# One block for the experts and the stage between two layers, with folds beside the last down product, spread routing and packed table chunks

## The chip, the cores and the metric

The kernel runs on one Trainium2 chip, on all 8 of its cores at once. Each core works on its own data, and no core waits for another. The metric is the device time in microseconds of the slowest core, as the median over runs.

Five engines of a core work side by side, each through its own queue in order: TensorE (matrix products into PSUM), VectorE, ScalarE, GpSimd, and SyncE, which here only issues transfers. Where one needs what another makes, it waits on a semaphore.

## What is computed

The input x is (4, 512, 256): four sequences of 512 rows. There are two layers, each a residual around an attention times a gated feed-forward part:

```python
x = L0_attn_x
xn = _layernorm(x, axis=-1)
s = _L0_attn_ref(xn, ...)            # 16 heads, low-rank q and kv, rope, causal softmax
g = _silu(_L0_ffn_ref(xn, ...))      # 7 routed experts, top 2, and a shared one
x = x + s * g
xn = _layernorm(x, axis=-1)
s = _L1_attn_ref(xn, ...)            # 16 heads, ranks 192 and 64 with rmsnorm, rope
g = _silu(_L1_ffn_ref(xn, ...))      # three weights of 688 x 256 read from a table of 16
x = x + s * g
```

The first feed-forward part adds a bias to the gates, takes the best two of seven experts, a softmax over these, and for each expert `u = xt @ Wup + bup`, `g = silu(u @ Wgate + bgate) * u`, `g @ Wdown + bdown`. The second has no stored weights: `w = lut[idx]` with 4-bit indices, for gate, up (688 x 256) and down (256 x 688).

## The kernel before

A pair of cores shares one sequence. Both compute the first layer for all 512 columns; in the second each takes two of the four tiles of 128 columns for its queries (OWN is 256) and all columns for its keys. Everything is held transposed, with the 256 features as DC = 2 chunks of 128 partitions. Products that must be accurate are three matmuls, high by high, high by low and low by high (`matmul3`), so that each operand is split by ScalarE (high part) and VectorE or GpSimd (low part).

The stages follow each other in one program. Each stage is a block: a queue for every engine, written out by hand. A block ends in a barrier of all engines with the clearing of its semaphores (L109 to L112 in the profile). They are:

- `heads` of layer 0 with an opening (`start`): layer norm, latents, then 16 heads in pairs p. Even heads have e = 0, odd ones e = 1. For each head TensorE makes scores by four tiles of queries, VectorE takes the negated row maximum (`maxes`, L1020), ScalarE the exponential with row sums (`exps`, L938), TensorE transposes the probabilities two heads later and multiplies by the values. `turns` on VectorE (L1005 to L1008) rotates the queries and keys of the next pair; `Folds` multiplies two stored weights of a pair into one ("fold") and splits it.
- `experts`: first the attention's output product, then 8 experts as a pipeline up, gate, down on TensorE, ScalarE, VectorE and GpSimd, with the weights split on the way. The down product of an expert is accumulated in `down_ps`. At the end SiLU (L1333), the product with the attention (L1392) and the residual (L1395) give the new X, in halves of 256 columns.
- `between`: layer norm of X, latent queries and keys of layer 1, rms norms, and the folds of all 8 pairs. SyncE loads folds 4 to 7 as buffers come free; the first four and the small tables have been loaded during the experts. TensorE's order is mean, fold 0, variance, folds 1 and 2, keys, own queries, folds 3 and 4, sums of squares, folds 5 and 6, transposed values, fold 7.
- `heads` of layer 1: the same loop with two query tiles per head (TILES = 2), `turns` with its last add on VectorE (L1014).
- `finish`: gate, up and down products of the second feed-forward part over 6 tiles of 128 of the 768 padded inner rows, the output product, the gate and the sum.

Router (`Router`): a chain of small VectorE operations on 128x32 values, each waiting for the one before. `vector_pick` stands in the first layer's heads behind the last maximum of heads 0 and 1, `vector_logits` of head 2, `vector_probs` of head 5.

Table weights ("chunks"): the 4608 columns of the second feed-forward weights are made in 16 chunks of 288 columns beside the other work: chunks 0 to 5 in the first heads, 6 to 8 in the experts, 9 in `between`, 10 to 15 in the second heads. For one chunk VectorE prepares bit masks (`lut_prepare`, L278, L279, four of L285), GpSimd makes 8 leaves of 288 columns (L294; in the second layer ScalarE makes four of them, L303), and VectorE selects among them by predicated copies (`lut_select`, L318): the first level as two pieces of 128x576, then one of 576 and one of 288. ScalarE and GpSimd write the high and low part (L329, L337). The padded columns of the last chunk are set to zero by one more predicated copy (L322). In the second layer `turns(p)` begins with the first piece of a chunk of two pairs ago, and the second piece stands behind the last maximum of the even head:

```python
def turns(p):
    if layer == 1 and p - 2 in chunk_of:
        lut_select(nc, dve, g, lut, chunk_of[p - 2], FIRST_HALF)
...
if e == 0 and p + 1 < PAIRS:
    turns(p + 1)
maxes(h, TILES - 1)
```

## Time and profile before

| | us |
|---|---|
| median of three runs | 424.85 (423.82 to 426.55) |
| the profiled execution | 424.79 |
| span of its slowest core, first to last instruction | 423.0 |
| spans of the 8 cores | 418.8 to 423.0 |
| TensorE, VectorE, ScalarE, GpSimd busy | 338.7, 298.2, 224.3, 176.5 |
| mean granted TensorE clock, by core | 0.922 to 0.933 |

All rows are of the slowest core, core 5. A time in brackets behind an instruction is the engine's idle time before it and what ended it. The duration of an instruction overlaps with the next by its latency, so a chain is read from start to start. Granted clock 1.00 means TensorE at 2.4 GHz, 0.50 at 1.2 GHz.

### The profile page before, as it was taken

The page shows a single profiled execution, that of the slowest core. Times are in us where ns is not written, and L with a number is a line of the kernel's source. Part 1 is how long each engine was busy: PE and PEld are TensorE (multiplying, and loading weights), DVE is VectorE, ACT ScalarE, POOL GpSimd, SP SyncE. Part 2 cuts the span into 40 slices and gives each one's busy share as a digit, 9 for nine tenths or more (in the row PEclk, how much of TensorE's full clock was granted, in tenths as well). Part 3 has the DMA queues.
Part 4 walks back from the last instruction along what each step waited for, and adds up shares of the span by engine and source line. Part 5 has one row for each costly group of instructions (what it writes and reads, how often), then busy time and mean ns, then how long its engine had stood idle before and what let it go on. Part 6 is the DMA issues. An engine that isn't in the chain of part 4 may idle for free. (4 is left out here: it accounts for less than half of the span.)

```text
span 423.0 us, 5950 instructions; the slowest of 8 cores (418.8 to 423.0 us)
## 1 busy us (share of the span) xinstructions
PE 338.7 (80%) x1772; PEld 240.2 (57%) x1772; DVE 298.2 (70%) x639; ACT 224.3 (53%) x570; POOL 176.5 (42%) x202
## 2 busy tenths in 40 slices
PE   5776959989889777999996978597778866667795
PEld 3553636556566443777774746465556544444595
DVE  2778885998888882029989888599546787777231
ACT  2733545665855654346272725344627666776430
POOL 1085234568778831429595941313002222324100
PEclk9989799999899979899999998778969999998899
DMA  7521003304331110414628150045000101000000
GB/s 198 142 64 44 19 2 101 88 3 102 83 107 40 41 35 6 134 68 149 222 78 239 40 187 7 2 121 191 2 0 7 34 17 30 13 24 17 11 1 25
DMA packets 17128, 28.48 MB, mean 67 GB/s; under 512 B 3172, under 2 KB 9664, under 8 KB 16968
## 3 DMA queue, kind: packets, MB, share of 16 engines
q1 hardware_dynamic: 15080, 26.04, 20.7%
q10 hardware_dynamic: 2016, 2.07, 1.8%
q8 instruction: 14, 0.23, 0.2%
q14 instruction: 18, 0.15, 0.1%
HBM read 27.78 MB, written 0.32 MB: 66 GB/s over the span
## 5 line engine op out<-in xcount | busy, mean ns | idle before, releaser
L294 POOL TENSOR_SCALAR all_lut_leaf<-all_lut_bit,all_lut_steps,all_lut_table 128x288 f32<-128x288 int32 x104 | 65.3, 642 | 47.7 <-DVE all_lut_bits L285 47.0
L938 ACT ACTIVATE hd_probs<-hd_s_ps,hd_negmax 128x128 f32<-128x128 f32 (+2 forms) x96 | 51.7, 544 | 58.2 <-DVE hd_negmax L1020 57.7
L318 DVE COPY_PREDICATED all_lut_leaf<-all_lut_bits,all_lut_leaf 128x576 f32<-128x576 uint8 x64 | 59.2, 944 | 17.4 <-ACT all_lut_leaf L303 10.8
L873 PE MATMUL hd_t_ps<-all_identity,hd_probs 128*128 128x128 f32 x256 | 41.7, 288 | 12.9 <-ACT hd_probsT L947 12.6
L1020 DVE TENSOR_REDUCE hd_negmax<-hd_s_ps 128x1 f32<-128x128 f32 (+2 forms) x96 | 44.6, 500 | 8.7 <-PE hd_s_ps L854 5.9
L873 PEld LDWEIGHTS hd_t_ps<-all_identity,hd_probs 128*128 128x128 f32 x256 | 30.0, 147 | 28.2 <-issue 22.1
L337 POOL TENSOR_TENSOR all_lut_weights_lo<-all_lut_leaf,all_lut_weights_hi 128x288 fp32r<-128x288 f32 x16 | 13.3, 833 | 71.0 <-ACT all_lut_weights_hi L329 71.0
L947 ACT ACTIVATE hd_probsT<-hd_t_ps 128x128 f32<-128x128 f32 (+1 forms) x64 | 25.4, 432 | 22.3 <-PE hd_t_ps L873 22.3
L852 PE MATMUL hd_s_ps<-at0i_KE,hd_QE 128*128 128x128 f32 (+3 forms) x64 | 27.3, 541 | 6.1 <-ACT hd_probs L938 3.2
L1111 POOL TENSOR_TENSOR head_outputs<-head_outputs_unsplit,head_outputs 128x512 fp32r<-128x512 f32 (+1 forms) x14 | 15.0, 1072 | 23.0 <-ACT head_outputs L953 22.7
L852 PE MATMUL hd_s_ps<-at0i_KO,hd_QO 128*128 128x128 f32 (+3 forms) x64 | 22.1, 455 | 2.6 <-ACT hd_probs L938 2.6
L1342 DVE SCALAR_TENSOR_TENSOR moe_UL<-moe_up_ps,moe_b_up,moe_UH 128x512 fp32r<-128x512 f32 x16 | 11.2, 741 | 18.4 <-ACT moe_UH L1294 18.4
L852 PE MATMUL hd_s_ps<-at_KE,hd_QE 128*128 128x256 f32 (+1 forms) x32 | 14.1, 523 | 11.8 <-ACT hd_probs L938 9.6
L881 PE MATMUL hd_o_ps<-hd_probsT,at0i_V 128*64 128x512 f32 (+3 forms) x128 | 21.1, 477 | 1.4 <-ACT hd_probsT L947 1.4
L852 PE MATMUL hd_s_ps<-at_KO,hd_QO 128*128 128x256 f32 (+1 forms) x32 | 14.8, 548 | 9.1 <-ACT hd_probs L938 9.1
L1307 ACT ACTIVATE moe_GH<-moe_G 128x512 fp32r<-128x512 f32 x16 | 9.6, 634 | 21.3 <-DVE moe_G L1366 21.3
L1107 POOL TENSOR_TENSOR hd_QE<-all_gate,hd_RS 64x512 f32<-64x512 f32 x7 | 11.0, 1568 | 20.2 <-DVE hd_RS L1008 19.4
L938 ACT ACTIVATION_READ_ACCUMULATOR hd_probs<-hd_s_ps,hd_negmax 128x1 f32 x96 | 19.1, 199 | 0.0
L78 PE MATMUL moe_down_ps<-moe_GH,moe_hi_down 128*128 128x512 f32 x32 | 13.0, 406 | 6.8 <-DVE moe_GL L1371 6.8
L852 PEld LDWEIGHTS hd_s_ps<-at0i_KE,hd_QE 128*128 128x128 f32 x64 | 13.1, 243 | 9.2 <-issue 7.8
L881 PEld LDWEIGHTS hd_o_ps<-hd_probsT,at0i_V 128*64 128x64 f32 x128 | 9.1, 147 | 14.1 <-issue 11.1
L1212 POOL TENSOR_TENSOR moe_lo_up<-at_moe_raw_up,moe_hi_up 128x512 fp32r<-128x512 f32 x8 | 10.3, 1283 | 15.9 <-ACT moe_hi_up L1288 15.9
(315 smaller groups left out, 980.8 us busy)
## 6 DMA issues: line engine op xcount, KB each, us to landing
weights_to_fold<-in_fold SPq DMA_DIRECT2D x8, 640.0 KB, 4.8
at0i_stage_fold<-in_fold SPq DMA_DIRECT2D x8, 448.0 KB, 5.1
at_moe_raw_up<-in_w_up SPq DMA_DIRECT2D x8, 256.0 KB, 5.3
at_moe_raw_gate<-in_w_gate SPq DMA_DIRECT2D x8, 256.0 KB, 5.3
at_moe_raw_down<-in_w_down SPq DMA_DIRECT2D x8, 256.0 KB, 4.0
all_lut_index<-in_index ACTq DMA_DIRECT2D x14, 144.0 KB, 3.3
head_outputs_unsplit<-inv_sums SPq DMA_DIRECT2D x14, 128.0 KB, 4.0
at0i_stage_plain<-in_plain SPq DMA_DIRECT2D x8, 192.0 KB, 4.8
```

Of the source, the lines that this page charges most:

```text
L78: nc.tensor.matmul(out, w_hi, x_hi, start=first, stop=False)
L294: nc.gpsimd.tensor_scalar(g["leaf"][:, i, :], g["bit0"][:], g["steps"][:, i:i + 1], g["table"][:, 2 * i:2 * i + 1], ALU.mult, ALU.add).the ...
L318: nc.vector.copy_predicated(at[:, part, 0, :], mask, at[:, part, gap, :]).then_inc(lut.level_done, 1)
L337: nc.gpsimd.tensor_tensor(g["LL"][:, cols], g["leaf"][:, 0, :], plain(g["LH"][:, cols]), ALU.subtract).then_inc(lut.lo, 1)
L852: nc.tensor.matmul(out, q[:, p % 2, i * P:(i + 1) * P], kk[:, p % st.kbuf, 0:SEES[i] * P], start=True, stop=False)
L873: mm = nc.tensor.transpose(t_ps[i % 2][:, j * P:(j + 1) * P], PR[:, h % BACK, starts[i] + j, :], ident[:])
L881: mm = nc.tensor.matmul(o_ps[e * LAT:(e + 1) * LAT, FIRST[j] * P:NQ], st.V[:, j, :], PT[:, e, j, FIRST[j] * P:NQ], start=j == 0, stop=j == ...
L938: nc.scalar.activation(PR[:, h % BACK, starts[i]:starts[i + 1], :], score(h, i).rearrange("p (j n) -> p j n", j=SEES[i]), ACT.Exp, bias=NM ...
L947: nc.scalar.activation(PT[:, h % 2, 0:SEES[i], i * P:(i + 1) * P], t_ps[i % 2][:, 0:SEES[i] * P].rearrange("p (j n) -> p j n", j=SEES[i]), ...
L1020: nc.vector.tensor_reduce(NM[:, h % BACK, i:i + 1], score(h, i), AX.X, ALU.max, negate=True).then_inc(s.max_done, 1)
L1111: nc.gpsimd.tensor_tensor(st.outs.lo[:, p, :], scaled(p), plain(st.outs.hi[:, p, :]), ALU.subtract).then_inc(s.o_lo, 1)
L1342: ins = V.scalar_tensor_tensor(out=UL[:, e % 2, m, :], in0=ups[e % 2][:, m, :], scalar=b_up[:, e, m:m + 1], in1=plain(UH[:, e % 2, m, :]), ...
```

## The change

1. `experts` and `between` are one block. The barrier after the experts is gone; `between` becomes a set of functions called at the end of the experts' queues. Its tiles are placed by hand (`Over`), partly on the place of the experts' up weights, and its PSUM tiles are the experts' banks.
2. Fold 0 is multiplied ahead of the last down product, fold 1 behind it, ahead of the mean. Folds 2 and 3 stand behind the variance, fold 4 behind the own queries. On VectorE folds 0 and 1 stand ahead of normalise, 2 and 3 behind the own columns. Folds 1, 3, 5 and 7 use the second pair of banks.
3. The last down product runs one output half after the other; SiLU, product and residual follow by output half. The splitting of the latent weights moves ahead of them.
4. The chunk of `between` is gone: the table weights are packed without padding into 15 chunks (688 rather than 768 inner rows, the last tile of `finish` has 48), so nothing is set to zero, and one of the four masking operations is left out.
5. The first level is selected as one piece of 128x1152 (in two pieces as before in the first heads, but for the last chunk there). In the second layer it stands whole behind the even head's last maximum; `turns` no longer begins with a piece.
6. The router is spread: highest value of the first at head 1, pick at head 2, the same at heads 3 and 4, logits at head 5, probabilities at head 8, each behind the reciprocal of the head before, ahead of folds and rotation. ScalarE's exponentials for it move from head 3 to head 6.

```diff
-LUT_CHUNKS = 16
+LUT_CHUNKS = 15
...
-LUT_START, LUT_HEADS0, LUT_EXPERTS, LUT_BETWEEN, LUT_HEADS1 = 0, range(1, 6), range(6, 9), 9, range(10, 16)
+LUT_START, LUT_HEADS0, LUT_EXPERTS, LUT_HEADS1 = 0, range(1, 6), range(6, 9), range(9, 15)
...
-    for bit in (1, 2, 3, 0):
-        if bit == 0:
-            dve.wait_ge(lut.bits_done, 6 * chunk + 5)
-        every = sum((1 << bit if bit else LUT) << (8 * i) for i in range(WORD))
+    for bit in range(1, LUT_BITS):
+        every = sum((1 << bit) << (8 * i) for i in range(WORD))
...
-                if layer == 1 and p - 2 in chunk_of:
-                    lut_select(nc, dve, g, lut, chunk_of[p - 2], FIRST_HALF)
...
+                if layer == 0:
+                    if h in (1, 3):
+                        router.vector_highest(nc, dve, h // 2)
+                    if h in (2, 4):
+                        router.vector_pick(nc, dve, h // 2 - 1)
+                    if h == 5:
+                        router.vector_logits(nc, dve)
+                    if h == 8:
+                        router.vector_probs(nc, dve)
...
-                if layer == 0:
-                    if h < 2:
-                        router.vector_pick(nc, dve, h)
-                    if h == 2:
-                        router.vector_logits(nc, dve)
-                    if h == 5:
-                        router.vector_probs(nc, dve)
-                if e == 0 and p - 1 in chunk_of:
-                    placed = () if p + 1 == PAIRS else (FIRST_LEVEL if layer == 0 else FIRST_HALF)
-                    if len(placed) < len(FIRST_LEVEL):
-                        lut_select(nc, dve, g, lut, chunk_of[p - 1], FIRST_LEVEL[len(placed):])
+                if e == 0 and p - 1 in chunk_of and (layer == 1 or p + 1 == PAIRS):
+                    lut_select(nc, dve, g, lut, chunk_of[p - 1], FIRST_LEVEL)
...
+                if e == EXPERTS - 1:
+
+                    pe.wait_ge(s.glu_lo, DC * (e + 1))
+                    for m in range(DC):
+                        for c in range(DC):
+                            mm = weigh(down_ps, "down", e, m, c, GH[:, e % 2], GL[:, e % 2], False, c == DC - 1)
+                        mm.then_inc(s.down_ready, 1)
+                    return
...
+                if e == EXPERTS + 1:
+                    closing.tensor_first(pe)
                 if e >= 2:
                     down(e - 2)
+            closing.tensor(pe)
...
+            closing.scalar_weights(act)
             act.wait_ge(s.glu_done, DC * EXPERTS)
-            for h in range(HALVES):
-                nc.scalar.activation(GATE[:, :, half(h)], down_ps[:, :, half(h)], ACT.Silu).then_inc(s.gated, 1)
+            for m in range(DC):
+                act.wait_ge(s.down_ready, EXPERTS + m)
+                nc.scalar.activation(GATE[:, m, :], down_ps[:, m, :], ACT.Silu).then_inc(s.gated, 1)
+            closing.scalar(act)
...
+    def tensor_first(pe):
+
+        pe.wait_ge(before.scaled, EXPERTS - 1)
+        pe.wait_ge(before.up_lo, EXPERTS - 1)
+        folds.tensor(nc, pe, 0, 0)
+
+    def tensor(pe):
+
+        pe.wait_ge(before.scaled, EXPERTS)
+        pe.wait_ge(before.up_lo, EXPERTS)
+        folds.tensor(nc, pe, 1, 1)
+        pe.wait_ge(before.silu_done, DC * EXPERTS)
+        pe.wait_ge(before.added, DC)
+        for h in range(HALVES):
+            norm.tensor_mean(nc, pe, h)
+        for h in range(HALVES):
+            norm.tensor_variance(nc, pe, h)
+        folds.tensor(nc, pe, 2, 2)
+        folds.tensor(nc, pe, 3, 3)
+        pe.wait_ge(s.w_lo, 2)
...
+        folds.scalar(nc, act, 0, 0)
+        act.wait_ge(norm.sem.has_eps, 1)
+        for h in range(HALVES):
+            norm.scalar_square(nc, act, h)
+        norm.scalar_rstd(nc, act)
+        folds.scalar(nc, act, 1, 1)
+        for h in range(HALVES):
+            norm.scalar_high(nc, act, h)
...
+        for h in range(HALVES):
+            norm.vector_centre(nc, dve, h)
+        folds.vector(nc, dve, 0, 0)
+        folds.vector(nc, dve, 1, 1)
+        for h in range(HALVES):
+            norm.vector_normalise(nc, dve, h)
+        for h in range(HALVES):
+            norm.vector_low(nc, dve, h)
```

## Rows read from the trace of the kernel before

**Rows 1.** The page: busy us by engine; a transfer, KB and us to landing
```profile
PE 338.7 (80%) x1772; PEld 240.2 (57%) x1772; DVE 298.2 (70%) x639; ACT 224.3 (53%) x570; POOL 176.5 (42%) x202
...
weights_to_fold<-in_fold SPq DMA_DIRECT2D x8, 640.0 KB, 4.8
```

**Rows 2.** Busy time by stretch: PE, PEld, DVE, ACT, POOL, PEclk, DMA share, GB/s
```profile
27.00:168.00 141.00, 118.88 (x607) 74.09 (x607) 110.08 (x259) 79.93 (x247) 81.13 (x90) 0.92 0.19 50
183.00:266.00 83.00, 72.79 (x294) 54.88 (x292) 70.25 (x94) 41.94 (x73) 51.05 (x47) 0.98 0.37 117
270.40:279.90 9.50, 9.49 (x28) 7.29 (x29) 7.54 (x19) 5.21 (x9) 5.06 (x8) 0.50 0.22 73
...
352.00:363.30 11.30, 8.00 (x53) 5.43 (x53) 8.69 (x25) 7.85 (x22) 3.83 (x6) 1.00 0.10 27
```

**Rows 3.** VectorE's waits, 28 to 152 us: total, times, longest
```profile
DVE hd_RS L1005 <- PE hd_fold_ps L80: 6.1, 6, 2.2
...
DVE at0i_w_latent_lo L394 <- ACT at0i_w_latent_hi L385: 4.9, 6, 1.2
```

**Rows 4.** VectorE's order of time, router blocks and the maxima behind: start, us
```profile
37.01 0.09 DVE L664 MEMSET hd_route<- 128x32 f32 x1
...
40.63 1.09 DVE L1020 TENSOR_REDUCE hd_negmax<-hd_s_ps 128x1 f32<-128x128 f32 x3
...
54.95 0.90 DVE L676 TENSOR_TENSOR hd_route<-hd_route,at_moe_logits 128x32 f32<-128x32 f32 x1
...
57.79 1.07 DVE L1020 TENSOR_REDUCE hd_negmax<-hd_s_ps 128x1 f32<-128x128 f32 x3
...
78.71 0.34 DVE L686 TENSOR_TENSOR hd_route_row<-hd_route_row 128x4 f32<-128x4 f32 x1
...
81.48 1.09 DVE L1020 TENSOR_REDUCE hd_negmax<-hd_s_ps 128x1 f32<-128x128 f32 x3
```

**Rows 5.** TensorE's order of time, from the experts to the keys
```profile
270.40 3.75 PE L426 MATMUL be_mean_ps<-all_x,all_ones 128*128 128x256 f32 x8 [4.55 <-PEq L112]
273.95 1.81 PE L374 MATMUL be_fold_ps<-weights_to_fold 128*128 128x64 f32 x8
...
276.74 3.55 PE L432 MATMUL be_var_ps<-be_squares,all_ones 128*128 128x256 f32 x8
...
284.18 0.36 PE L78 MATMUL be_k_ps<-all_normed_hi,be_WH 128*128 128x256 f32 x1 [0.85 <-DVE all_normed_lo L449]
```

**Rows 6.** VectorE's order of time, from the residual to the last fold
```profile
267.81 1.28 DVE L1395 TENSOR_TENSOR all_x<-all_gate,all_x 128x512 f32<-128x512 f32 x2
...
283.35 1.29 DVE L449 TENSOR_TENSOR all_normed_lo<-all_gate,all_normed_hi 128x512 fp32r<-128x512 f32 x2
...
299.39 0.88 DVE L1571 SCALAR_TENSOR_TENSOR be_CQ<-be_CQ,be_qnorm,be_rms_rstd 128x256 f32<-128x256 f32 x2 [2.81 <-ACT be_rms_rstd L1509]
...
304.60 0.42 DVE L400 TENSOR_TENSOR at_plain_lo<-weights_to_fold,at_plain_hi 128x256 fp32r<-128x256 f32 x1
```

**Rows 7.** VectorE's order of time, one pair of the second layer
```profile
362.56 0.80 DVE L318 COPY_PREDICATED all_lut_leaf<-all_lut_bits,all_lut_leaf 128x576 f32<-128x576 uint8 x1 [1.90 <-ACT all_lut_leaf L303]
363.25 0.41 DVE L1005 TENSOR_TENSOR hd_RS<-hd_pj_ps,loaded_ahead 128x256 f32<-128x256 f32 x1
...
366.14 0.78 DVE L318 COPY_PREDICATED all_lut_leaf<-all_lut_bits,all_lut_leaf 128x576 f32<-128x576 uint8 x1
...
370.23 1.01 DVE L1020 TENSOR_REDUCE hd_negmax<-hd_s_ps 128x1 f32<-128x512 f32 x2
...
373.82 0.80 DVE L318 COPY_PREDICATED all_lut_leaf<-all_lut_bits,all_lut_leaf 128x576 f32<-128x576 uint8 x1 [1.91 <-ACT all_lut_leaf L303]
```

**Rows 8.** ScalarE's order of time, the same pair: leaves and transposed tiles
```profile
360.36 2.17 ACT L303 ACTIVATE all_lut_leaf<-all_lut_bit,all_lut_table,all_lut_steps 128x288 f32<-128x288 int32 x4
...
363.98 0.86 ACT L947 ACTIVATE probsT<-hd_t_ps 128x256 f32<-128x256 f32 x2
```

**Rows 9.** VectorE's order of time in the experts, a select beside GpSimd
```profile
218.96 3.70 DVE L318 COPY_PREDICATED all_lut_leaf<-all_lut_bits,all_lut_leaf 128x576 f32<-128x576 uint8 x2 [0.97 <-POOL all_lut_leaf L294]
```

More of the change, by code:

```diff
@@ L1139, in project, with experts @@
     return mm
-def experts(nc, a, g, lut, moe, st, ahead):
+def experts(nc, a, g, lut, moe, st, ahead, later, own, above):
     X, XH, XL, GATE, ident = (g[i] for i in ("X", "XH", "XL", "GATE", "ident"))
@@ L1170, in experts @@
         SMALL = 16 * 3
+        banks = [t[:, m, :] for t in (ups[0], ups[1], gate_ps, down_ps) for m in range(DC)]
+        closing = between(nc, a, g, lut, later, own, ahead, k.part("be"), above, split_at, banks, s)
         block = k.stack.enter_context(nc.Block())
@@ L1226, in _ @@
                     lut_leaves(nc, pool, g, lut, chunk_of[e])
+            closing.gpsimd(pool)
         @block.tensor
@@ new lines, in tensor @@
+            mm.then_inc(s.k_ready, 1)
+        pe.wait_ge(s.own_lo, 1)
+        for m in range(KQ):
+            cols = slice(m * P, (m + 1) * P)
+            for c in range(DC):
+                mm = matmul3(nc, q_ps[:, m, :], WH[:, 0, c, cols], WL[:, 0, c, cols], own.XH[:, c, :], own.XL[:, c, :],
+                             c == 0, c == DC - 1)
+        mm.then_inc(s.q_ready, 1)
+        folds.tensor(nc, pe, 4, 4)
+        pe.wait_ge(s.rms_squared, 1)
+        nc.tensor.matmul(mk_ps[:], g["ones"][:], SQK, start=True, stop=True).then_inc(s.sums_ready, 1)
@@ new lines, in tensor, with scalar_weights @@
+        pe.wait_ge(s.rms_squared, 2)
+        for c in range(KQ):
+            mm = nc.tensor.matmul(mq_ps, g["ones"][:], SQQ[:, c, :], start=c == 0, stop=c == KQ - 1)
+        mm.then_inc(s.sums_ready, 1)
+        folds.tensor(nc, pe, 5, 5)
+        folds.tensor(nc, pe, 6, 6)
+        pe.wait_ge(s.kv_ready, 1)
+        turn_values(nc, pe, k, KV, g["ident"], v_ps).then_inc(s.v_ready, 1)
+        folds.tensor(nc, pe, 7, 7)
+    def scalar_weights(act):
+        act.wait_ge(ahead, LOADED_AHEAD)
+        act.wait_ge(before.up_ready, EXPERTS)
+        for i in range(2):
+            nc.scalar.activation(WH[:, i], w[i], ACT.Copy).then_inc(s.w_hi, 1)
```

446 lines of the change are left out of this document (205 added, 241 removed).

## Prediction, made before the changed kernel was timed

> **What bounds the kernel now.** I read the page first: TensorE is busy 338.7 us and VectorE 298.2 us of the 423.0 us span [rows 1], and the chain that ended last covers only the final products, so it says nothing of the other stages. I then cut the span into stages with the view of busy time by stretch [rows 2]. The first layer's heads (27 to 168 us) keep VectorE busy 110.1 of 141 us and TensorE 118.9, the experts (183 to 266) TensorE 72.8 of 83, and a pair of heads of the second layer (352 to 363.3) no engine more than 8.7 of 11.3. A mean over the span would hide that each stage has its own limit.
>
> For the first layer's heads I took VectorE's waits [rows 3] and its order of time [rows 4]. It waits for others in short pieces, 6.1 us for products to rotate and 4.9 us for folds split by ScalarE, while the router's small operations are queued where maxima could already run.
>
> From the experts to the second layer I took TensorE's and VectorE's order of time [rows 5, 6]. TensorE idles 4.55 us, until 270.40, and in the stretch that follows its granted clock is 0.50, that is 1.2 of 2.4 GHz, until 279.9 [rows 2]. It idled, then ran slow. VectorE is what ends late there: its last fold piece starts at 304.60 [rows 6].
>
> In the second layer's heads VectorE has a period of 11.26 us, from 362.56 to 373.82, and once in each it idles 1.90 us until ScalarE has written four table leaves [rows 7, 8].
>
> All sums are made against the profiled execution, 424.79 us for its span of 423.0, which is 0.06 us off the median of the three runs, 424.85. One per cent, 4.2 us, is about what a measurement of this kernel can tell from no change.
>
> **Second layer's heads.** Before, `turns` begins with half of the first table level, and that select waits for the leaves. In-order VectorE holds the rotation, the maximum behind it and, through the exponentials, TensorE. The change drops this call; the whole level is selected behind the even head's last maximum.
> Take 0 as the start of the odd head's second exponential. ScalarE's four leaves follow it at 0.7, end at 2.8 (2.17 us, [rows 8]), and the select starts at 2.9. From there VectorE is busy: 0.69 to the rotation (362.56 to 363.25), 2.9 for rotation and maximum (363.25 to 366.14), 4.1 for the second half, one maximum, the scaled output, two later levels and the preparation (366.14 to 370.23), 0.7 for the maximum that releases the next exponential [rows 7]. That makes 11.3, the period.
> After, the rotation starts once the sums of the exponential are there, at about 0.95. Then: rotation and maximum 2.9, to 3.85; the whole level, two pieces less a little, 1.35, to 5.2; one maximum 0.35, to 5.55; then a new wait, since the reciprocal needs the even head's exponential, which ScalarE starts only behind the leaves and two transposed tiles (363.98 and 0.86 more is 5.16 after the same 0, [rows 8]) and ends at 5.8: to 5.95; output, levels and preparation, 4.1 less 0.7 for the half select, 0.35 for the maximum counted above and 0.2 for the removed masking, 2.85, to 8.8; maximum and release 0.75, to 9.55. So 11.26 becomes about 9.6: 1.7 us in each of the five periods that hold such a rotation, 8.4 us. The deleted zeroing of padded columns and one masking piece in the last pairs give 0.5, taken as 0.3 as the tail is partly ScalarE's. Term: **-8.7**. Upper bound of the gain: VectorE without the new wait, 9.0 a period, -11. Lower: only half the 1.90 idle is regained, -5. TensorE's 8.0 us in a period [rows 2] fit into 9.6.
>
> **One piece instead of two.** A piece of 576 elements takes 0.78 us undisturbed [rows 7]; the trace has none of 1152, so it costs between one piece and two, 0.8 to 1.56 a time. I take 1.35, near the upper end, since all its elements are still passed. The Trainium skill (Perfetto Trace Analysis, Optimizing Scalar/DVE Operations) puts a fixed access cost of about 60 ns on a VectorE instruction in SBUF; an estimate from it is 0.5 us over nine such selects. The sum does not need it.
>
> **Router.** Before, four blocks stand behind the last maximum of heads 0, 1, 2 and 5. Three are seen in [rows 4]: 37.01 to 40.63, 54.95 to 57.79 and 78.71 to 81.48, together 9.2 us; the fourth is the same chain as the second half of the first, undisturbed, about 1.3. After, the work is the same but in six smaller blocks ahead of folds and rotations, where VectorE waits up to 1.2 us for ScalarE or 2.2 us for TensorE [rows 3]. Followed head by head: the first maxima of head 1 start 3.6 earlier, but 2.7 comes back ahead of the fold, which is no longer waited for; the second head gains 2.6 at its rotation; moving the logits out of head 2 makes it 5.4; a pick in head 4 falls into TensorE's wait; the logits come back at head 5 with 1.1 to 2.8 less a wait of 0.4; the probabilities leave head 5 (2.8) and return at head 8, of whose 2.7 about 1.2 falls into the wait for GpSimd's leaves. Net -4.5. Bounds: no gain if TensorE is late in all these places, -6.5 if every wait of [rows 3] in the region is filled. One masking operation less on each of six chunks is mostly inside the wait for GpSimd's leaves: -0.3. Term: **-4.8**.
>
> **Experts.** The tiles move to other addresses; three first levels become one piece and three masks go. TensorE's 10 us of idle lie in three repeats behind GpSimd and VectorE. Term: **-0.5**, bounds +1 and -1.5.
>
> **Experts and the stage between as one block.** Before, X ends at 269.09 (267.81 and 1.28 more, [rows 6]) and the first mean starts at 270.40 [rows 5].
> After: fold 0 goes ahead of the last down product. At full clock it costs TensorE 1.5 us (the same fold takes 2.8 at half, 273.95 to 276.74). But output half 0 of the last product is now complete six matmuls before the end, so SiLU, product and sum start on it early; following both halves, X ends near 269.4. No barrier: mean at 269.5, 0.9 earlier.
> Fold 0 is then not between mean and variance: 2.8 less there, and at full clock each of 16 fp32 matmuls takes about 0.23 instead of 0.44. Against that the split of fold 1 stands ahead of normalise on VectorE and behind the exponential on ScalarE: 1.6 more. Its first key matmul, at 284.18, comes 3.4 earlier if the clock stays at half and 5.9 if it stays full. Weight splitting, preparation and four selects leave the stage too; they stood beside the variance, so they count nothing alone.
> From the end of the low parts (284.64) to the scaled queries (299.39) VectorE's path is 14.75 now, of which 2.81 is the wait at its end: TensorE was held on fold 4 ahead of the squares' sums. After, fold 3 is done on TensorE before the keys and fold 4 finds its bank free, so the logarithms and the exponential are ready first and VectorE's own operations set it. They are the same ones in another order: 14.75 less 2.81 is 11.94, less 0.6 for two short waits inside it, 11.35, so 3.4 less. The rest, to the last fold, is as now.
> Queues: SyncE's loads of folds 4 to 7 follow the loads ahead on the same queue; plain part 4 waits for fold 0's split, near 273, and fold 5 queues behind it, with about 5 us of transfer (4.8 in [rows 1]), before TensorE asks for fold 4 at about 283. The table load for the logarithm follows SiLU and lies under the product and sum.
> Full clock gives -9.3, half -6.8, half with each fold late by one bank -5. After only some 0.8 us of idle I expect the clock to stay up for most of it: **-8.0**. The Trainium skill (TensorE: Matmul & The Clock Gate, Part 1) says that idling lets the clock fall to half and sustained work brings it back; by that rule alone the term is the full -9.3, and the trace agrees in direction [rows 2, 5].
>
> **Last stage.** The sixth tile has 48 rows rather than 128, but the moving columns stay 256. TensorE's time there follows these, so 0. Table chunks drop from 16 to 15; the dropped one is the one of the stage between, counted above.
>
> **Sum.** -8.7 - 4.8 - 0.5 - 8.0 = -22.0: 424.8 becomes **402.8 us**.
>
> **The rivals.**
> A. The second layer's period does not shrink, since the exponential behind leaves and copies, or TensorE, ends last instead. For it: 8.0 and 7.85 us of work are in 11.3 already [rows 2]. Against: each has over 3 us of idle. Price 8.4: 411. Chance 0.13.
> B. Router blocks only move their stall, and the clock stays at half after X. Price 4.8 and 3: 410.6. Chance 0.10.
> C. The long select collides with GpSimd. Two pieces took 3.70 beside it [rows 9] against 1.56 alone; if all six of the second layer do, 2.1 to 2.3 each, 13 us: 416. Against: GpSimd's leaves end before. The Trainium skill (SBUF — State Buffer, SBUF: two separate sides) has VectorE and GpSimd hold a shared port pair for a whole instruction; the slow pieces in [rows 9] agree. Chance 0.04.
> D. Slower: denser VectorE order leaves TensorE's products in short bursts, and the clock is at half through the second layer's heads. Its 8.0 us become some 14 a pair (each step 0.12 becomes 0.21), the period 14 instead of 11.3; over eight pairs 22 us more, while the other terms give 13: 434. It decides once the period passes 12.9. Against: granted clock 1.00 there now, with more idle than after. Chance 0.03.
> E. More than forecast (no new wait, full clock, all router waits filled): 393 to 396. Chance 0.05.
> F. The terms of both stages of heads fail and the block joins with little: 417 to 424, mostly within 1%. Chance 0.04.
>
> **Numbers.** The forecast itself, 396.5 to 409, has 0.61. With A and B the range is **396.5 to 412**, about 0.8. Faster by over 1%: 0.61, A, B, C, E and a little of F, 0.93; within 1% 0.04; slower 0.03.
>
> **What would show it.** Second layer: the starts of ScalarE's leaves 9.6 apart, no wait for them ahead of the rotation, a short one at the reciprocal. Router: head 6's maxima some 6 us earlier after head 5's block is gone, about 4.5 at the end of the first layer's heads. Join: mean within 0.3 us of X, clock 1.00 through it, last fold 8 us earlier relative to the last gate product. A period over 10.5, clock 0.50 after X, or a first layer's heads as long as now would make it wrong.

## The result, and the profile after

| | before | after |
|---|---|---|
| median of four runs on one chip, us | 425.6 (423.8 to 426.6) | 396.1 (395.6 to 399.4) |
| ratio after to before, 95% interval | | 0.932 (0.927 to 0.938) |

The change saves 6.8%, 29 us. The forecast was 402.8 us with a range of 396.5 to 412: the sign was right, but the median is 0.4 us below the low end, within the noise of it, and most terms were mis-sized. Cut into stages by the same landmarks in both traces (the median over the eight cores of each stage's length), it reads:

| stage | before | after | saved | forecast |
|---|---|---|---|---|
| first layer's heads, to the first product of the experts | 167.8 | 159.1 | 8.7 | 4.8 |
| experts, to the last gate product's low part | 93.0 | 90.8 | 2.2 | 0.5 |
| join: from there to the first product of the second heads | 42.7 | 37.6 | 5.1 | 8.0 |
| second layer's heads | 92.3 | 80.8 | 11.6 | 8.7 |
| last stage, to its last product | 20.2 | 19.0 | 1.2 | 0 |

Four stages gave more than forecast and one gave less. The rows below are of core 5 of the changed kernel, whose span is 390.1 us. On cores 2 and 3 of that profiled execution (396.4 and 397.6 us) the granted clock was lower than on the others, 0.888 and 0.878 against 0.947 to 0.960, so no row is taken from them. First the busy time by stretch, which answers to [rows 2] (first heads, experts, from mean to first key product, one pair of the second heads; the first window reaches 1.6 us into the experts; columns PE, PEld, DVE, ACT, POOL, granted clock, DMA share, GB/s):

```profile
27.00:159.10 132.10, 113.00 (x614) 71.39 (x615) 106.07 (x255) 81.46 (x249) 81.40 (x89) 0.97 0.20 55
174.00:256.00 82.00, 72.95 (x308) 55.70 (x307) 70.00 (x98) 45.24 (x79) 52.82 (x47) 0.98 0.43 127
254.80:264.10 9.30, 7.08 (x41) 5.32 (x41) 5.55 (x12) 5.52 (x14) 0.00 (x0) 1.00 0.32 91
325.00:334.00 9.00, 7.79 (x57) 5.41 (x55) 7.91 (x21) 7.71 (x22) 4.38 (x7) 1.00 0.13 36
```

A pair of the second heads is 9.0 us long instead of 11.3 with nearly the same work in it. The stretch behind X has the clock at 1.00 where [rows 2] had 0.50. And the first heads' mean clock rose from 0.92 to 0.97, which I had not read as a clue.

VectorE's order of time in a pair of the second heads, which answers to [rows 7]:

```profile
325.33 0.17 DVE L1048 RECIPROCAL hd_inv_sums<-hd_sums 128x2 f32<-128x2 f32 x1 [0.52 <-ACT hd_probs L961]
325.42 0.42 DVE L1026 TENSOR_TENSOR hd_RS<-hd_pj_ps,loaded_ahead 128x256 f32<-128x256 f32 x1
...
327.66 0.68 DVE L1041 TENSOR_REDUCE hd_negmax<-hd_s_ps 128x1 f32<-128x512 f32 x1
328.26 1.45 DVE L342 COPY_PREDICATED all_lut_leaf<-all_lut_bits,all_lut_leaf 128x1152 f32<-128x1152 uint8 x1
329.60 0.40 DVE L1041 TENSOR_REDUCE hd_negmax<-hd_s_ps 128x1 f32<-128x256 f32 x1
330.39 0.17 DVE L1048 RECIPROCAL hd_inv_sums<-hd_sums 128x2 f32<-128x2 f32 x1 [0.38 <-ACT hd_probs L961]
...
332.46 0.40 DVE L310 TENSOR_SCALAR all_lut_bits<-all_lut_bits 128x72 int32<-128x72 int32 x3
332.77 1.01 DVE L1041 TENSOR_REDUCE hd_negmax<-hd_s_ps 128x1 f32<-128x512 f32 x2
334.30 0.17 DVE L1048 RECIPROCAL hd_inv_sums<-hd_sums 128x2 f32<-128x2 f32 x1 [0.52 <-ACT hd_probs L961]
```

The wait for the leaves is gone, the long select runs behind the even head's 512-wide maximum, and the new wait at the reciprocal is there, 0.38 us. The period, 325.33 to 334.30, is 8.97 us where 9.6 was forecast.

The join, TensorE's order of time, which answers to [rows 5]:

```profile
254.80 1.97 PE L444 MATMUL moe_gate_ps<-all_x,all_ones 128*128 128x256 f32 x8 [0.88 <-DVE all_x L1437]
257.41 1.99 PE L450 MATMUL moe_down_ps<-be_squares,all_ones 128*128 128x256 f32 x8 [0.64 <-ACT be_squares L472]
...
273.20 0.65 PE L397 MATMUL moe_up_ps<-weights_to_fold 128*64 128x256 f32 x4
276.51 1.33 PE L392 MATMUL moe_up_ps<-weights_to_fold 128*128 128x64 f32 x8 [2.66 <-DVE at_folded L415]
...
279.73 1.81 PE L392 MATMUL moe_up_ps<-weights_to_fold 128*128 128x64 f32 x8
...
285.78 0.55 PE L82 MATMUL hd_pj_ps<-at_latent_q_hi,at_w_latent_hi 128*128 128x256 f32 x1 [3.19 <-PEq L116]
```

And VectorE beside it, which answers to [rows 6]:

```profile
272.39 1.56 DVE L1593 COPY at_own_x<-all_x 128x256 f32<-128x256 f32 x2
273.99 1.72 DVE L1596 COPY_PREDICATED at_own_x<-loaded_ahead,all_x 128x256 f32<-128x256 int32 x2
275.62 0.41 DVE L412 TENSOR_TENSOR at_w_latent_lo<-moe_up_ps,at_w_latent_hi 128x256 fp32r<-128x256 f32 x1
275.95 0.41 DVE L415 TENSOR_TENSOR at_folded<-moe_up_ps,at_folded 128x256 fp32r<-128x256 f32 x1
...
281.99 0.42 DVE L412 TENSOR_TENSOR at_w_latent_lo<-moe_up_ps,at_w_latent_hi 128x256 fp32r<-128x256 f32 x1 [0.97 <-ACT at_w_latent_hi L403]
283.06 0.42 DVE L415 TENSOR_TENSOR at_folded<-moe_up_ps,at_folded 128x256 fp32r<-128x256 f32 x1 [0.64 <-ACT at_folded L405]
```

Up to the keys it goes as forecast: the idle of 4.55 us ahead of the mean is 0.88, and the mean takes 1.97 us at full clock. Behind them there is a new loss. Fold 6 waits 2.66 us, since its banks are held by fold 4, whose split stands behind the copying of X's own columns, 3.2 us (272.39 to 275.62). TensorE then runs slow (1.81 us for the eight matmuls of a fold that take 1.00 at full clock; the granted clock is 0.50 from 277 to 294 us, far into the second heads), ScalarE and VectorE wait for fold 7, and the barrier's idle of 3.19 us follows.

### The profile page after: what moved, and what is told of

The parts are those of the page before. It is cut to its first block and busy times, and to the rows that moved or that the text cites. A ratio compares the mean times of both kernels' runs of the same rounds, so it can differ in the third digit from the quotient of the medians.

```text
span 397.6 us, 5882 instructions; the slowest of 8 cores (389.8 to 397.6 us)
## 1 busy us (share of the span) xinstructions
PE 345.2 (87%) x1772; PEld 247.7 (62%) x1772; DVE 281.2 (71%) x603; ACT 224.0 (56%) x569; POOL 177.2 (45%) x192
## 5 line engine op out<-in xcount | busy, mean ns | idle before, releaser
L319 POOL TENSOR_SCALAR all_lut_leaf<-all_lut_bit,all_lut_steps,all_lut_table 128x288 f32<-128x288 int32 x96 | 60.2, 642 | 37.5 <-DVE all_lut_bits L310 34.7
L961 ACT ACTIVATE hd_probs<-hd_s_ps,hd_negmax 128x128 f32<-128x128 f32 (+2 forms) x96 | 51.6, 544 | 35.1 <-DVE hd_negmax L1041 34.2
L342 DVE COPY_PREDICATED all_lut_leaf<-all_lut_bits,all_lut_leaf 128x576 f32<-128x576 uint8 (+2 forms) x50 | 52.1, 1053 | 7.3 <-POOL all_lut_leaf L319 3.6
L896 PE MATMUL hd_t_ps<-all_identity,hd_probs 128*128 128x128 f32 x256 | 43.6, 297 | 9.9 <-ACT hd_probsT L970 9.6
L896 PEld LDWEIGHTS hd_t_ps<-all_identity,hd_probs 128*128 128x128 f32 x256 | 31.3, 151 | 26.4 <-issue 20.3
L1132 POOL TENSOR_TENSOR head_outputs<-head_outputs_unsplit,head_outputs 128x512 fp32r<-128x512 f32 (+1 forms) x14 | 19.6, 1398 | 18.6 <-ACT head_outputs L976 18.3
L875 PE MATMUL hd_s_ps<-at0i_KE,hd_QE 128*128 128x128 f32 (+3 forms) x64 | 23.6, 479 | 3.1 <-POOL at0i_KO L1128 2.2
L1384 DVE SCALAR_TENSOR_TENSOR moe_UL<-moe_up_ps,moe_b_up,moe_UH 128x512 fp32r<-128x512 f32 x16 | 11.2, 741 | 19.9 <-ACT moe_UH L1334 19.9
L875 PE MATMUL hd_s_ps<-at_KE,hd_QE 128*128 128x256 f32 (+1 forms) x32 | 16.4, 599 | 2.6 <-DVE hd_QO L1035 2.3
L82 PE MATMUL moe_down_ps<-moe_GH,moe_hi_down 128*128 128x512 f32 x32 | 14.5, 452 | 4.5 <-DVE moe_GL L1413 4.5
L1240 POOL TENSOR_TENSOR moe_lo_up<-at_moe_raw_up,moe_hi_up 128x512 fp32r<-128x512 f32 x8 | 11.3, 1409 | 15.9 <-ACT moe_hi_up L1328 15.9
L970 ACT ACTIVATE probsT<-hd_t_ps 128x256 f32<-128x256 f32 (+1 forms) x32 | 14.7, 482 | 4.7 <-PE hd_t_ps L896 4.4
L1408 DVE TENSOR_TENSOR moe_G<-moe_UP,all_gate 128x512 f32<-128x512 f32 x16 | 17.0, 1103 | 0.1
```

Source lines behind the costliest of these rows:

```text
L82: nc.tensor.matmul(out, w_hi, x_hi, start=first, stop=False)
L319: nc.gpsimd.tensor_scalar(g["leaf"][:, i, :], g["bit0"][:], g["steps"][:, i:i + 1], g["table"][:, 2 * i:2 * i + 1], ALU.mult, ALU.add).the ...
L342: nc.vector.copy_predicated(at[:, part, 0, :], mask, at[:, part, gap, :]).then_inc(lut.level_done, width // 2 if level == 1 else 1)
L875: nc.tensor.matmul(out, q[:, p % 2, i * P:(i + 1) * P], kk[:, p % st.kbuf, 0:SEES[i] * P], start=True, stop=False)
L896: mm = nc.tensor.transpose(t_ps[i % 2][:, j * P:(j + 1) * P], PR[:, h % BACK, starts[i] + j, :], ident[:])
L961: nc.scalar.activation(PR[:, h % BACK, starts[i]:starts[i + 1], :], score(h, i).rearrange("p (j n) -> p j n", j=SEES[i]), ACT.Exp, bias=NM ...
```

## The experiments

Every run has a ratio to the kernel before, measured on its own chip; the changed kernel itself gave 0.932 and, measured again, 0.929 (below). Differences in time under 1% between two such kernels are not clear of noise; the stage lengths carry the argument there. Stage lengths are medians over the cores, as in the table above.

**The select ahead of the rotation.** The second layer's order of before, in the changed kernel:

```diff
+                    if layer == 1 and p - 2 in chunk_of:
+                        lut_select(nc, dve, g, lut, chunk_of[p - 2], (FIRST_LEFT,))
                     src = pj_ps[1 - i][:, 0:cols]
...
-                    lut_select(nc, dve, g, lut, chunk_of[p - 1], FIRST_LEVEL)
+                    lut_select(nc, dve, g, lut, chunk_of[p - 1], FIRST_LEVEL if p + 1 == PAIRS else (FIRST_RIGHT,))
```

> The changed kernel, but in the second layer the left half of the first table level is again selected ahead of the rotation, and the right half behind the even head's last maximum. Theory (this select held the rotation until ScalarE's leaves were there): the period of a pair of heads goes from 8.97 us back to 10.5 to 11.3, in five periods 8 to 11 us, so 404 to 407 us against 396; the wait for the leaves ahead of the rotation is back at 1.5 to 2 us. Rival (the period shrank by the smaller masking and the deleted zeroing): the period stays under 9.6 and the time rises by less than 3 us.

Measured 402.4 us, ratio 0.942 (0.939 to 0.945). The second heads take 87.9 us instead of 80.8, 7.1 more; every other stage is the same within 0.2. The wait for the leaves is back (1.91 us) and the period is 10.56 us, as expected; the sum over the periods and the time came out below the 8 to 11 us and the 404 to 407 us expected. And the converse, in the kernel before:

```diff
-                if layer == 1 and p - 2 in chunk_of:
-                    lut_select(nc, dve, g, lut, chunk_of[p - 2], FIRST_HALF)
...
-                    placed = () if p + 1 == PAIRS else (FIRST_LEVEL if layer == 0 else FIRST_HALF)
+                    placed = () if p + 1 == PAIRS or layer == 1 else FIRST_LEVEL
```

> The kernel before, with only the second layer's select moved: the whole first level (two pieces) behind the even head's last maximum. My prediction of this part, 11.26 to 9.6 us a period, gives 8.4 us less for it: 416 to 417. If the measured 11.5 us of the second layer's heads is this move alone, 413 to 414. Rival (another engine sets the period unless the masking shrinks too): under 4 us less, over 421.

Measured 421.3 us, ratio 0.987 (0.984 to 0.990), that is 5.7 us (4.4 to 6.9) less than before on its chip; its second heads take 84.8 instead of 92.3 us, 7.5 less, at a period of 9.7 us. The time fell by less than the 8.4 forecast and by more than the rival's 4 (whose 421 was reckoned from 425, where the kernel before took 427.8 on this chip). Why the slowest core shows 5.7 of the stage's 7.5 was not followed up. So the move is worth 7.1 to 7.5 us in its stage by both roads, and the stage's 11.6 hold 4 more that are not this move.

**The fourth masking operation.**

```diff
-LUT_PREPARED = 5
+LUT_PREPARED = 6
...
+    dve.wait_ge(lut.bits_done, LUT_PREPARED * chunk + 5)
+    every = sum(LUT << (8 * i) for i in range(WORD))
+    nc.vector.tensor_scalar(words[:, 0, :], words[:, 0, :], every, None, ALU.bitwise_and).then_inc(lut.bits_done, 1)
```

> The changed kernel with the fourth masking operation on each chunk put back (on a plane that nothing reads now). Theory (it is not its own 0.1 us, it stalls beside GpSimd's low part: four took 1.12 us in the second layer, three take 0.40): second layer's heads 3 to 4 us longer, first layer's heads 1 to 3, experts 0 to 1.5, so 400 to 404 us. Rival (my prediction's price, 0.2 us or less a chunk and partly hidden): 1 us or less in the second layer's heads and 396.5 to 398 in all.

Measured 402.2 us, ratio 0.941 (0.933 to 0.948). The second heads take 85.3 us, 4.5 more; the first heads 0.7 to 1.8 more (159.8 against 159.1 and 158.1 in the two profiles of the changed kernel); the experts none (90.1 against 90.8). The order of time of VectorE, then of GpSimd, in this kernel:

```profile
322.00 0.41 DVE L310 TENSOR_SCALAR all_lut_bits<-all_lut_bits 128x72 int32<-128x72 int32 x3
322.44 0.68 DVE L313 TENSOR_SCALAR all_lut_bits<-all_lut_bits 128x72 int32<-128x72 int32 x1
323.05 1.01 DVE L1044 TENSOR_REDUCE hd_negmax<-hd_s_ps 128x1 f32<-128x512 f32 x2
...
331.73 0.41 DVE L310 TENSOR_SCALAR all_lut_bits<-all_lut_bits 128x72 int32<-128x72 int32 x3
332.16 0.71 DVE L313 TENSOR_SCALAR all_lut_bits<-all_lut_bits 128x72 int32<-128x72 int32 x1
```

```profile
322.24 0.83 POOL L358 TENSOR_TENSOR all_lut_weights_lo<-all_lut_leaf,all_lut_weights_hi 128x288 fp32r<-128x288 f32 x1 [8.31 <-ACT all_lut_weights_hi L350]
```

Three masks start one behind the other in 0.41 us in all. The fourth, of the same 128x72, takes 0.68 and ends within 0.05 us of GpSimd's low part (322.24 + 0.83 = 323.07). Through it the next maxima, and with them the whole period, come 0.76 us later (331.73 less 322.00 is 9.73 against 8.97). The forecast had 0.2 for it.

**One piece or two.**

```diff
-FIRST_LEVEL, FIRST_PIECES, LATER_LEVELS = (FIRST_WHOLE,), (FIRST_LEFT, FIRST_RIGHT), ((2, slice(0, 2)), (3, slice(0, 1)))
+FIRST_LEVEL, FIRST_PIECES, LATER_LEVELS = (FIRST_LEFT, FIRST_RIGHT), (FIRST_LEFT, FIRST_RIGHT), ((2, slice(0, 2)), (3, slice(0, 1)))
```

> The changed kernel with the first table level selected in two pieces of 128x576 instead of one of 128x1152, everywhere. Theory (the cost follows the elements): two pieces issue in 1.38 to 1.40 us, the one in 1.34, so 0.05 us a time, under 0.5 us in all. Rival (a piece has a fixed cost worth removing, 0.2 us or more each): 2 us or more. Rival C the other way (the long one collides with GpSimd): two pieces are faster than one.

Measured 399.3 us, ratio 0.935 (0.931 to 0.939). My theory, under 0.5 us, missed, and so did the rival's reason, a fixed cost of a piece: nothing in the second heads (81.1 against 80.8), which have six such selects, but 2.3 us in the experts, 93.2 against 90.8, with three, which is all that the change had gained there. VectorE's rows in the experts, two pieces and then, from the changed kernel, one:

```profile
206.27 3.70 DVE L342 COPY_PREDICATED all_lut_leaf<-all_lut_bits,all_lut_leaf 128x576 f32<-128x576 uint8 x2 [0.97 <-POOL all_lut_leaf L319]
```
```profile
205.22 2.51 DVE L342 COPY_PREDICATED all_lut_leaf<-all_lut_bits,all_lut_leaf 128x1152 f32<-128x1152 uint8 x1 [1.03 <-issue]
```

GpSimd splits weights there, one operation behind the other. It was the separate pieces that lost time to them, each once; the long one loses 1.07 us (2.51 less its 1.44 alone) and the two lose 2.3. Rival C had this the wrong way round. The first layer's heads still have two pieces, so one piece was tried there next, beside the changed kernel once more.

```diff
-FIRST_LEVEL, FIRST_PIECES, LATER_LEVELS = (FIRST_WHOLE,), (FIRST_LEFT, FIRST_RIGHT), ((2, slice(0, 2)), (3, slice(0, 1)))
+FIRST_LEVEL, FIRST_PIECES, LATER_LEVELS = (FIRST_WHOLE,), (FIRST_WHOLE,), ((2, slice(0, 2)), (3, slice(0, 1)))
```

> The changed kernel once more, unaltered, beside the next three on one chip: 396 us, ratio 0.93 to the kernel before. It is what the other three of this call are set against.

> The changed kernel with the first table level as one piece of 128x1152 in the first layer's heads too, where it is two pieces. In the experts two pieces took 3.65 to 3.72 us beside GpSimd's splits and the one piece 2.47 to 2.52, 1.2 us less, since the first piece waits for one GpSimd operation and the second for the next. Theory (each instruction of VectorE waits once for the GpSimd operation that holds the port): two pieces take 2.55 beside GpSimd's rotated additions here, one takes 1.9 to 2.0, in five chunks 1 to 3 us less. Rival (the additions just start later and hold the rotation instead): no change.

The changed kernel: 396.0 us, 0.929 (0.924 to 0.933). With one piece: 392.5 us, 0.918 (0.914 to 0.923), and the first heads end at 155.5 instead of 158.1. The select between the rotations (rows of the changed kernel, then of this one) takes 1.1 us less. It is as short as alone, since it now starts ahead of GpSimd's addition, and that is what gets longer:

```profile
44.81 2.55 DVE L342 COPY_PREDICATED all_lut_leaf<-all_lut_bits,all_lut_leaf 128x576 f32<-128x576 uint8 x2
```
```profile
45.98 1.43 DVE L342 COPY_PREDICATED all_lut_leaf<-all_lut_bits,all_lut_leaf 128x1152 f32<-128x1152 uint8 x1
46.21 2.31 POOL L1128 TENSOR_TENSOR hd_QE<-all_gate,hd_RS 64x512 f32<-64x512 f32 x1 [5.71 <-DVE hd_RS L1029]
```

(GpSimd's addition took 1.68 us in the changed kernel measured beside it. With two pieces only the second one was slow, 1.89 us against 0.80: the first started ahead of the addition, as the one piece does.)

**The router at its old places**, in the changed kernel (ScalarE's exponentials for it go back from head 6 to head 3 with it):

```diff
-                    if h in (1, 3):
-                        router.vector_highest(nc, dve, h // 2)
...
+                    if h < 2:
+                        router.vector_highest(nc, dve, h)
+                        router.vector_pick(nc, dve, h)
+                    if h == 2:
+                        router.vector_logits(nc, dve)
+                    if h == 5:
+                        router.vector_probs(nc, dve)
```

> The changed kernel with the router's operations back at their old places: whole picks behind the last maximum of heads 0 and 1, logits behind head 2, probabilities behind head 5. Theory from the stage times (the first layer's heads ended 8.7 us earlier and the fourth mask accounts for 0.7 of it): 7 to 8 us longer there, 403 to 405 us against 396. My prediction's own price of this part, 4.5 us: 400 to 401. Rival B (the blocks only move their stall): within 1 us, 396 to 397.

Measured 406.4 us, ratio 0.952 (0.947 to 0.957). The first heads end at 168.2, 9 us later; all other stages are unchanged. So the router accounts for the first heads' whole gain, twice my price. Where the excess lies is seen head by head on core 5. The first pick, 3.7 us in one block behind the last maximum of head 0 (36.62 to 40.36), holds the maxima of head 1, and TensorE waits:

```profile
42.08 0.77 PE L875 MATMUL hd_s_ps<-at0i_KE,hd_QE 128*128 128x128 f32 x2 [3.37 <-ACT hd_probs L961]
```

The granted clock is 0.50 from 41.9 us on for some 3 us. In the changed kernel this wait is 1.00 us and the clock stays at 1.00. Then, at the last maximum of head 2 this kernel is 4.1 us behind the changed one (53.13 against 49.08), at the first of head 5 it is 9.6 behind (73.32 against 63.70), and there it stays. Its rows in between, the order of time of VectorE, ScalarE and TensorE, and the busy time by stretch:

```profile
53.13 0.67 DVE L1041 TENSOR_REDUCE hd_negmax<-hd_s_ps 128x1 f32<-128x512 f32 x1
53.72 0.92 DVE L699 TENSOR_TENSOR hd_route<-hd_route,at_moe_logits 128x32 f32<-128x32 f32 x1
...
56.58 1.08 DVE L1041 TENSOR_REDUCE hd_negmax<-hd_s_ps 128x1 f32<-128x128 f32 x3
```
```profile
57.22 0.37 ACT L961 ACTIVATE hd_probs<-hd_s_ps,hd_negmax 128x128 f32<-128x128 f32 x1 [2.61 <-DVE hd_negmax L1041]
```
```profile
59.97 1.73 PE L896 MATMUL hd_t_ps<-all_identity,hd_probs 128*128 128x128 f32 x7 [4.12 <-ACT hd_probsT L970]
```
```profile
60.00:64.00 4.00, 4.00 (x15) 3.25 (x16) 2.54 (x6) 2.38 (x9) 0.79 (x1) 0.50 0.31 74
64.00:68.00 4.00, 4.00 (x17) 2.13 (x16) 1.83 (x4) 2.75 (x8) 0.00 (x0) 0.77 0.72 196
68.00:72.00 4.00, 4.00 (x27) 2.67 (x24) 1.78 (x5) 0.61 (x3) 2.59 (x2) 1.00 0.00 2
```

The logits stand between two heads' maxima, ScalarE waits 2.61 us for a maximum, TensorE 4.12 us for ScalarE, and then TensorE runs at the half clock for some 6 us: 15 matmuls in four us where 27 fit later. Of the 5.6 us lost between the two marks, 0.7 is router work that the changed kernel has elsewhere (2.9 us of logits here, 2.2 of the second pick there); the other 4.9 or so fall where this wait and this clock are; what each of the two is worth was not separated. The kernel before has the same wait, 4.10 us until 61.18. In the changed kernel it is 1.40 us and the clock stays up:

```profile
53.19 0.95 PE L896 MATMUL hd_t_ps<-all_identity,hd_probs 128*128 128x128 f32 x7 [1.40 <-ACT hd_probsT L970]
```

From 56 to 68 us the mean granted clock is 0.72 or 0.86 on every one of the eight cores, in the kernel before and in this one; from 48 to 60 us it is 1.00 on all eight in the changed kernel.

**The folds at their old places, in the one block.**

```diff
-        folds.tensor(nc, pe, 0, 0)
...
-        folds.tensor(nc, pe, 1, 1)
...
         for h in range(HALVES):
             norm.tensor_mean(nc, pe, h)
+        folds.tensor(nc, pe, 0, 0)
         for h in range(HALVES):
             norm.tensor_variance(nc, pe, h)
+        folds.tensor(nc, pe, 1, 1)
```

(The first line taken away stood ahead of the last down product, the second ahead of the mean. ScalarE's fold 0 goes behind the squares again, VectorE's fold 1 behind normalise.)

> The changed kernel, still one block, but folds 0 and 1 stand where they were before: fold 0 between mean and variance, fold 1 behind the variance, none ahead of or behind the last down product. Theory (TensorE idles over 4 us until X is done and then runs at the half clock, and the folds lie on the path again): from the last gate product's split to the end of the low parts 4 to 6 us longer, granted clock 0.50 in it, 400 to 402 us. Rival (the one block without the barrier is what gave the time, wherever the folds stand): under 2 us, 398 at most.

This fell on the other side: 394.7 us, ratio 0.923 (0.919 to 0.927), no slower than the changed kernel and in the join 1.8 us shorter (35.8 against 37.6); the second heads are 1.2 us shorter too (79.6 against 80.7), as on six cores the clock is back at 1.00 some 6 us earlier in them (core 5: at 288 instead of 294 us). Rows of core 5, TensorE:

```profile
253.68 1.97 PE L444 MATMUL moe_gate_ps<-all_x,all_ones 128*128 128x256 f32 x8 [2.29 <-DVE all_x L1437]
255.49 1.00 PE L392 MATMUL moe_up_ps<-weights_to_fold 128*128 128x64 f32 x8
256.42 0.65 PE L397 MATMUL moe_up_ps<-weights_to_fold 128*64 128x256 f32 x4
257.00 1.99 PE L450 MATMUL moe_down_ps<-be_squares,all_ones 128*128 128x256 f32 x8
```

The idle is 2.29 us, not over 4, and on six cores the clock stays at 1.00 behind it. On cores 1 and 7 the mean takes 3.50 and 3.65 us, the half clock, and there mean to low parts is 11.2 and 11.3 us instead of 9.65. At full clock the fold between mean and variance is nearly free: variance starts 3.3 us after the mean instead of 2.6, while the fold ahead of the down product costs 1.0 us in front of X (6.4 us from the last gate product's low part to the mean, 5.5 here). The other 0.6 of the join's gain lies behind the scaled queries and was not traced. So the folds' move gives none of the join's gain; the rest of the join's changes does: no barrier, the output halves, the weight splitting and the table chunk out of the way, another order on VectorE. These were not taken apart. Where the clock falls they still matter: for the same some 3 us at the half clock, mean to low parts is 11.2 us here and 12.9 on core 0 of the kernel before. The folds in the gap only insure against the clock's fall.

**The copy of X's own columns.** First fold 4's split ahead of it, then the copy out of this stage altogether, to the second heads ahead of the first rotation:

```diff
-        take(g["X"], own.X, 1)
         folds.vector(nc, dve, 4, 4)
+        take(g["X"], own.X, 1)
```

> The changed kernel with one exchange on VectorE in the stage before the second layer: fold 4's split goes ahead of copying the own columns of X. After the change TensorE idles 2.66 us for this split and its granted clock is 0.50 from then into the second layer's heads. Theory: fold 6 starts some 2.5 us earlier, the clock stays at 1.00, the last fold ends 2 us earlier and the first products of the heads run at the full step, 2 to 4 us less in all, 392 to 394. Rival (VectorE's own work sets the last fold, and the clock falls at the stage's end anyway): under 1 us.

> As the exchange of fold 4's split, but the copying of the own columns of X leaves this stage: it goes ahead of the first rotation of the second layer's heads, where VectorE waits 2.9 us for the first products. Theory: it took VectorE 3.3 us beside GpSimd's additions, all on the path to the last fold, and costs 1.3 us hidden where it goes: 1 to 3 us less than the exchange alone, 390 to 392. Rival (TensorE and ScalarE then set the last fold, or the first rotation gets late): the same as the exchange alone.

Measured 395.1 us, ratio 0.922 (0.916 to 0.927), and 391.4 us, ratio 0.916 (0.913 to 0.919). The join is 36.3 and 34.0 us long against 37.5. For the first, that is all that is clear: its time is within the noise of the changed kernel's. In the first the idle ahead of fold 6 went, but the clock part of my expectation did not come: on core 5 and two more the granted clock still fell, behind the barrier (285 us) instead of ahead of it, on the other five still ahead of it, behind an idle of 2.20 us, and the second heads are as long as before the exchange (80.7 us). Of the second, TensorE asks for fold 6 at once and the copy costs nothing where it went:

```profile
274.81 0.65 PE L397 MATMUL moe_up_ps<-weights_to_fold 128*64 128x256 f32 x4
275.39 1.10 PE L392 MATMUL moe_up_ps<-weights_to_fold 128*128 128x64 f32 x8
```
```profile
283.74 0.50 DVE L1073 COPY at_own_x<-all_x 128x256 f32<-128x256 f32 x2 [1.68 <-PEq L116]
284.27 0.79 DVE L1076 COPY_PREDICATED at_own_x<-loaded_ahead,all_x 128x256 f32<-128x256 int32 x2
286.68 0.42 DVE L1026 TENSOR_TENSOR hd_RS<-hd_pj_ps,loaded_ahead 128x256 f32<-128x256 f32 x1 [1.62 <-PE hd_pj_ps L84]
```

Beside GpSimd's additions the same four operations took 3.2 us, here 1.3, and VectorE still waits 1.62 for the first product.

**The barrier.** From the last fold's split to the first product of the second heads it is 1.0 us before and 2.0 after.

```diff
+    k.named(" ".join(f"unused{i}" for i in range(30)))
```

> The changed kernel with 30 unused semaphores more in the block of the experts and the stage between, so that its end clears 30 more. The time from the last fold's split to the first product of the second layer's heads grew from 1.0 to 2.0 us with the change. Theory (the clearing is counted per semaphore): it grows by 0.5 to 1 us more. Rival (the length of that stretch is the barrier or code loading, whatever the count): under 0.1 us.

395.6 us. The stretch grew by 0.2 us, from 1.99 to 2.19: some 7 ns for each semaphore that is cleared. It lies between both expectations. The count explains a part of the added 1.0 us; the rest stays open. With the fourth mask, and with one piece in the first heads, TensorE's idle ahead of this product is 2.89 instead of 3.22 us, for no cause that these runs show.

**All of it together**: folds at their old places, the copy moved, one piece in the first heads.

> Three edits of the changed kernel together: folds 0 and 1 at their places of before (the run of that alone saved 1.4 us up to the mean), the own columns of X copied in the second layer's heads with fold 4's split directly, and the one-piece select in the first layer's heads. If the savings add (1.4 to 1.8, 4 to 5, 1 to 3), 387 to 390 us against 396. Rival (they overlap: with the folds behind, VectorE is later at the join's end): the same as the copy alone, 391.

388.0 us, ratio 0.908 (0.903 to 0.913), against 0.929 for the changed kernel beside it: 8 us less, 2.2%, as expected if the savings add. First heads 155.0, join 34.2. On five of the eight cores the clock falls behind the idle ahead of the mean (mean to low parts 11.2 us instead of 9.65), so the folds' old places give little or nothing here; 391.4 with the copy alone and 392.5 with the one piece alone nearly add.

## Why the prediction missed by a little

**Second layer's heads, forecast 8.7, measured 11.6.** The step "1.7 us in each of the five periods" for the moved select came at 1.5 to 1.6 a period, 7.1 to 7.5 us, with the mechanism as said: the wait ahead of the rotation gone, the reciprocal's wait in its place at 0.38 us. The term that was mis-sized is "0.2 for the removed masking": it is 0.76 a period, 4.5 us in the stage. [rows 7] had four masks and what follows in one sum of 4.1, so the stalled one was not seen by itself; its duration against its neighbours' would have shown it. The forecast's own upper bound, 9.0 a period, is what came.

**Router, forecast 4.8, measured 9.** The step that failed is the pricing of whole blocks behind the maxima by VectorE's own time. The first pick cost TensorE a 3.4 us wait and the logits a 4.1 us wait, each with the half clock behind it. So the walk was short already at head 2: its first rotation starts 4.0 us earlier (46.98 against 42.96 us) where 2.6 was said. The sign of it was in a row that I had: the first heads' clock was 0.92 [rows 2], and I read idle and half clock as one mechanism only behind X. The block "falls into TensorE's wait" where I said, at head 4, where 2.18 us of wait stay. Rival B's first half, that the blocks only move their stall, fell with the measured 9 us.

**Experts, forecast 0.5, measured 2.2.** "Three first levels become one piece" was the right line with a wrong rule, cost by elements. [rows 9] had the price: 3.70 against 1.56 is a loss for each of two pieces, and one piece saves one of them. I used that row only for rival C, against the change. The Trainium skill (SBUF — State Buffer, SBUF: two separate sides) has GpSimd and certain VectorE instructions, those with two inputs in SBUF among them, share a port pair that is held for a whole instruction; the trace agrees, the one piece taking 2.5 us there and the two 3.7. Fewer, longer instructions then pay the wait fewer times.

**Join, forecast 8.0, measured 5.1.** Three steps went the way that was said, with the clock at 1.00: the mean 0.7 earlier (0.9), the low parts 3.8 earlier relative to it (5.0), the scaled queries 3.3 earlier relative to those (3.4). Together that is 7.8 of 9.3. The 5.0 was wrong twice. Its parts, 2.8 and 3.4 less 1.6, add to 4.6, and core 5, from which they were read, measured 4.5; but core 5 had the clock at half for 9 us behind X, where cores 0 and 2, for instance, had it back after some 3 us, so the median is less. "The rest, to the last fold, is as now" failed: it grew by 1.6 us (5.6 to 7.2), as the order of VectorE was now the path, and fold 4's split behind 3.2 us of copying, which nobody waited for before, held TensorE. And the barrier cost 1.0 more: 7.8 - 1.6 - 1.0 is 5.2. The reason given for the gain was half wrong: the fold's removal from between mean and variance gives nothing once the clock is up. The clock at full is worth some 1.5 us from mean to low parts (9.65 against 11.2), the rest of the 3.8 is other changes of the stage, and the fold ahead of the last product costs 1.0 us.

**Last stage, forecast 0, measured 1.2.** The time does follow the moving columns, as said: the step between two products is the same. But before, TensorE idled 2.05 us at the barrier ahead of it and on seven cores the clock was down for 3 to 4 us. On core 0 it stayed at 1.00 behind the same 2.05 us, and the stage took 18.7 us, not 20.2: the difference is the clock's. After, it idled 1.74 and the clock was at 1.00 on all cores but 2 and 3 here, and, in the kernels built on this one, on all but two cores of two profiles. What shortened the idle was not tried, nor whether that is what kept the clock up.

Rivals A, B, C, D and F did not come. The time lies at the door of E, but not for E's reasons: the new wait is there, and the clock is at half from 277 to 294 us. It is a sum of errors, too little for both stages of heads and too much for the join.

## What to carry to other kernels

Price a small operation by what it holds up, not by its length: 2.9 us of router work cost some 5 us more where TensorE idled and its clock fell, and a mask of 0.1 us cost 0.76. Look for each longer idle of TensorE (here, 2.05 us and more) and read the granted clock in the stretch behind it, in every stage and on every core; each stage of this kernel had such a fall somewhere. Where VectorE and GpSimd work side by side, fewer and longer instructions beat short ones (in the experts and the first heads; alone it made no difference), and copies that nobody needs soon belong where VectorE waits for TensorE anyway.

## What was not expected of the hardware

- An idle of 2.29 us left the clock at full on six cores and at half on two, in one execution; 2.05 us brought it down on seven cores in the last stage of the kernel before and not on the eighth. On core 5, in the experts, 3.39 us left it at 1.00 in the kernel before (at 230 us), and 3.20 us brought it to 0.50 in the changed one (at 215 us). No single length decides it in these runs.
- One select of 128x1152 costs 1.44 us alone, as two of 128x576; beside GpSimd's splits it costs 2.5 and the two 3.7.
- Thirty semaphores more cost 0.2 us at a block's end.
